# Layer-norm statistics computed inside the preceding layer, and one of two returned-row sums computed on GpSimd

**Profile.** The page is one execution under the profiler, slowest core; times in us unless marked ns, Lnnn a source line. Parts: engine busy times, 40 slices in busy tenths (PEclk is TensorE's granted clock), DMA queues, the critical chain, the costliest instruction groups (busy, mean ns, idle before and its releaser), DMA issues. The chain is left out here.

```text
span 1583.5 us, 21598 instructions
## 1 busy us (share of the span) xinstructions
PE 1387.3 (88%) x7738; PEld 781.9 (49%) x7738; DVE 996.3 (63%) x1930; ACT 637.3 (40%) x1354; POOL 407.1 (26%) x424
## 2 busy tenths in 40 slices
PE   4599997989599778976999999999999779878998
PEld 2133334666233356653666666676344346653443
DVE  6588984723678765244889999854444565543444
ACT  4555553422243442221777777643322203224221
POOL 2244442455200024532434433312200001123000
PEclk9599997899799969986999999999999898959999
DMA  4121104211243060130111111120000200020000
GB/s 109 40 75 36 34 11 160 81 28 34 94 120 96 23 240 15 33 129 13 32 31 28 28 28 28 28 78 1 0 1 0 68 9 1 2 70 0 7 7 13
DMA packets 44140, 72.46 MB, mean 46 GB/s; under 512 B 11205, under 2 KB 24102, under 8 KB 43262
## 3 DMA queue, kind: packets, MB, share of 16 engines
q1 hardware_dynamic: 41354, 65.96, 13.7%
q0 software_dynamic: 2688, 5.21, 1.2%
HBM read 48.57 MB, written 14.29 MB: 40 GB/s over the span
## 5 line engine op out<-in xcount | busy, mean ns | idle before, releaser
L1967 ACT ACTIVATE prob<-sc,nmax 128x512 f32<-128x512 f32 (+3 forms) x256 | 131.6, 525 | 13.6 <-DVE nmax L2016 12.9
L2028 DVE TENSOR_SCALAR prob<-prob,inv 128x512 f32<-128x512 f32 (+3 forms) x256 | 125.8, 543 | 3.4
L552 DVE TENSOR_TENSOR su<-sg,pu 128x512 f32<-128x512 f32 x78 | 53.6, 687 | 115.5 <-ACT sg L491 115.5
L2016 DVE TENSOR_REDUCE nmax<-sc 128x2 f32<-128x1024 f32 (+3 forms) x128 | 102.3, 820 | 34.8 <-PE sc L1918 33.5
L2394 ACT ACTIVATE pt<-st 128x512 f32<-128x512 f32 (+1 forms) x192 | 90.2, 522 | 81.1 <-PE st L2305 55.2
L1977 ACT ACTIVATE probT<-tp 128x1024 f32<-128x1024 f32 (+1 forms) x96 | 84.7, 882 | 85.5 <-PE tp L1928 85.5
L427 PE MATMUL po<-hid,Wd 128*128 128x512 f32 x208 | 110.6, 614 | 7.6 <-DVE hid L556 7.6
L416 PE MATMUL pa<-xnT,Wg 128*128 (+1 forms) x208 | 110.3, 612 | 4.8 <-ACT su L479 4.1
L491 ACT ACTIVATE sg<-pa 128x512 f32<-128x512 f32 x78 | 46.6, 597 | 164.2 <-PE pg L420 164.2
L417 PE MATMUL pu<-xnT,Wu 128*128 (+1 forms) x208 | 109.1, 607 | 0.0
L1914 PE MATMUL sc<-kT,qT 64*128 64x128 f32 (+3 forms) x512 | 96.5, 475 | 4.5 <-POOL qT L1997 4.5
(11 more groups left out here) (350 smaller groups left out, 2808.9 us busy)
## 6 DMA issues: line engine op xcount, KB each, us to landing
vb<-v_rows SPq DMA_DIRECT2D x32, 256.0 KB, 5.2
shifted<-plain SPq DMA_DIRECT2D x128, 64.0 KB
outbox<-zeros SPq DMA_DIRECT2D x8, 512.0 KB, 6.0
back<-outbox SPq DMA_DIRECT2D x8, 512.0 KB, 6.5
Wg<-in_ff_wg SPq DMA_DIRECT2D x2, 1792.0 KB
Wu<-in_ff_wu SPq DMA_DIRECT2D x2, 1792.0 KB
Wd<-in_ff_wd SPq DMA_DIRECT2D x2, 1792.0 KB
rows_in<-xn SPq DMA_DIRECT2D x8, 256.0 KB, 4.6
```

The costliest lines, as they stand in the source:

```text
L1967: ins = nc.scalar.activation(prob[:, s % 3, e, at:at + w], sc[:, s % 2, e, at:at + w], ACT.Exp, bias=nmax[:, s % 3, e, i:i + 1], accum_out ...
L2016: ins = nc.vector.tensor_reduce(nmax[:, s % 3, :, i], sc[:, s % 2, :, at:at + w], AX.X, ALU.max, negate=True)
L2028: ins = nc.vector.tensor_scalar(p, p, inv[:, s % 3, e, i:i + 1], None, ALU.mult)
```

**Timings so far.**

| what | before |
| --- | --- |
| median of 3 runs | 1585.14 us (1583.21 to 1586.24) |
| the profiled execution's own time | 1585.65 us |
| its span | 1583.5 us |
| PE, DVE, ACT, POOL busy | 88%, 63%, 40%, 26% |

**Computes.**

```python
def _layernorm(x, axis=-1, eps=1e-05):
    m = jnp.mean(x, axis=axis, keepdims=True)
    v = jnp.var(x, axis=axis, keepdims=True)
    return (x - m) / jnp.sqrt(v + eps)
...
    x = x + _L0_attn_a_ref(_layernorm(x, axis=-1), ...)   # layer 1, decayed attention
    x = x + _L0_ffn_ref(_layernorm(x, axis=-1), ...)      # layer 2, capacity experts
    x = x + _L0_attn_b_ref(_layernorm(x, axis=-1), ...)   # layer 3, recurrent
    x = x + _L0_ffn_ref(_layernorm(x, axis=-1), ...)      # layer 4, capacity experts
    x = x + _L1_attn_a_ref(_layernorm(x, axis=-1), ...)   # layer 5, multi-query attention
    x = x + _L1_ffn_ref(_layernorm(x, axis=-1), ...)      # layer 6, dense experts with gates
    x = x + _L1_attn_b_ref(_layernorm(x, axis=-1), ...)   # layer 7, retention
    x = x + _L1_ffn_ref(_layernorm(x, axis=-1), ...)      # layer 8, dense experts with gates
```

**Modification.** Statistics of batches 0 to 2 are computed in layers 3, 6 and 7, in the tail of their VectorE programs, for the norms of layers 4, 7 and 8; behind layer 7 those three batches are also normalised there, on GpSimd. Behind layers 2 and 4, GpSimd adds the two returned rows of batches 1 to 3 to each other, and VectorE adds that sum to X. The fused projection of layer 1 is replaced by `project_add`, a block of its own that goes tile by tile. Some ScalarE tables are loaded early, and the first matmuls of the dense expert layers wait for two weight loads in place of five.

```diff
-class RowProjection:
-    (transposes, copies, products and sums of one batch inside norm_transpose)
+class Ahead:
+    BATCHES = B - 1
+    def count(self, own, b):
         for t in range(TPB):
+            ins = self.nc.vector.bn_stats(self.stats[:, b, t, :], self.X[:, b * TPB + t, :])
+        own.link(ins)
+    def spread(self, own, b):
+        for t in range(TPB):
+            ins = self.nc.vector.bn_aggr(self.mv[:, b, t, :], self.stats[:, b, t, :])
+        own.link(ins)
+        self.nc.vector.tensor_scalar(self.ve[:, b, :], ...).then_inc(self.var_ready.sem, 1)
+    def root(self, act, b): ...        # ScalarE Sqrt
+    def invert(self, dve, b): ...      # VectorE reciprocal
+    def normalise(self, pool, b): ...  # GpSimd, four tiles
+
+def project_add(nc, S, X, Y, W, ident, KT, bias_row=None, ones_row=None):
+            transposes(0)
+            for n in range(NT):
+                if n + 1 < NT:
+                    transposes(n + 1)
+                pe.wait_ge(copied.sem, copied.at(n + 1))
+                if n >= 2:
+                    pe.wait_ge(added.sem, added.at(n - 1))
+                for k in range(KT):
+                    ins = nc.tensor.matmul(op[:, n % 2, 0:P], yT[:, n % 2, k * P:(k + 1) * P], W[:, k, :], ...)
+                ins.then_inc(ready.sem, 1)
...
 norm_transpose, VectorE:
+            if ahead is not None:
+                ahead.count(own, B - 1)
+                if not NORMALISED:
+                    finish(0)
+                ahead.spread(own, B - 1)
+                for b in range(max(NORMALISED, 1), B):
+                    finish(b)
...
 RowsReturned:
     def sums(self, dve, own, b):
+        if b in self.JOINED:
+            dve.wait_ge(self.joined.sem, self.joined.at(self.JOINED.index(b) + 1))
+            own.link(self.nc.vector.tensor_tensor(X_b, X_b, back_0b, ALU.add))
+            return
+    def join(self, pool, b):
+        if b in self.JOINED:
+            pool.wait_ge(self.returned[b].sem, self.returned[b].at(16))
+            self.nc.gpsimd.tensor_tensor(back_0b, back_0b, back_1b, ALU.add).then_inc(self.joined.sem, 1)
...
 routed_experts, VectorE, last batch (layer 6), out of the loop:
+                    if counting and 1 <= f <= 2 * Ahead.BATCHES:
+                        (ahead.count, ahead.spread)[(f - 1) % 2](own, (f - 1) // 2)
 retention_heads, VectorE:
+                if late(t, 6) is not None:
+                    dve.wait_ge(added.sem, added.at(2 * late(t, 6) + 2))
+                    ahead.count(own, late(t, 6))
+                    ahead.spread(own, late(t, 6))
+                if late(t, 7) is not None:
+                    ahead.invert(dve, late(t, 7))
 recurrent, VectorE:
+                    if s >= SLOTS and q < Ahead.BATCHES:
+                        ahead.count(own, q)
+                        ahead.spread(own, q)
 mixed_model:
-                feed = attention_decay(...)
+                attention_decay(...)      # ends with project_add
```

More of the change, by code:

```diff
@@ L101, in stand_alone, with norm_transpose @@
     engine.sem_inc(signal.sem, 1)
-def norm_transpose(nc, S, X, xnT, ident, twice=False, gain=None, shift=None, xn=None, logits=None, Wr=None, load=None, pad=None, came=None, here=None, feed=None):
+def norm_transpose(nc, S, X, xnT, ident, twice=False, gain=None, shift=None, xn=None, logits=None, Wr=None, load=None, pad=None, came=None, here=None, feed=None, ahead=None):
     scale, offset = (1.0 + EPS, EPS * EPS) if twice else (1.0, EPS)
@@ L108, in norm_transpose @@
         room = Room(nc, ctx)
-        if xn is None:
+        if xn is None and not (ahead is not None and ahead.normalised):
             xn = room.sb("xn", [P, NT, P], F32)
-        stats, mv = room.sb("stats", [P, 2, TPB, 6]), room.sb("mv", [P, 2, TPB, 2])
-        ve, sd, rs = room.sb("ve", [P, B, TPB]), room.sb("sd", [P, B, TPB]), room.sb("rs", [P, B, TPB])
+        if ahead is None:
+            SLOTS, NORMALISED = 2, 0
+            stats, mv = room.sb("stats", [P, SLOTS, TPB, 6]), room.sb("mv", [P, SLOTS, TPB, 2])
+            ve, sd, rs = room.sb("ve", [P, B, TPB]), room.sb("sd", [P, B, TPB]), room.sb("rs", [P, B, TPB])
+        else:
+            SLOTS, NORMALISED = B, ahead.normalised
+            stats, mv, ve, sd, rs = ahead.stats, ahead.mv, ahead.ve, ahead.sd, ahead.rs
+            if NORMALISED:
+                xn = ahead.xn
         tp = room.ps("tp", [P, B, T], F32)
@@ L129, in _, with finish @@
             own = Steps(dve, S["dve"])
+            def finish(b):
+                dve.wait_ge(std_ready.sem, std_ready.at(b + 1))
+                nc.vector.reciprocal(rs[:, b, :], sd[:, b, :]).then_inc(rs_ready.sem, 1)
+                dve.wait_ge(rs_ready.sem, rs_ready.at(b + 1))
+                normalise(nc.vector, b, range(TPB - POOL_TILES)).then_inc(norm_ready.sem, 1)
+            if ahead is not None:
[5 more added lines that the diff above has]
+                    finish(b)
+                own.close()
+                return
             if feed is not None and feed.apart:
@@ L185, in _ @@
                 pad(pool)
-            for b in range(B):
+            joins = feed is not None and not feed.apart
+            if joins:
+                feed.join(pool, 1)
+            for b in range(NORMALISED, B):
+                if joins and b + 2 < B:
+                    feed.join(pool, b + 2)
                 pool.wait_ge(rs_ready.sem, rs_ready.at(b + 1))
@@ L205, in copy @@
                     nc.scalar.activation(dst, tp[:, b, :], ACT.Identity, bias=shift, scale=gain).then_inc(entered.sem, 1)
-            if feed is not None:
-                feed.copies(act, 0)
-                feed.copies(act, 1)
+            if ahead is not None:
+                for b in range(NORMALISED, B - 1):
+                    root(b)
+                copy(0)
+                root(B - 1)
+                for b in range(1, B):
+                    copy(b)
+                return
             root(0)
             for b in range(1, B):
-                if feed is not None and b + 1 < B:
-                    feed.copies(act, b + 1)
                 root(b)
@@ L242, in _ @@
                 score(B - 1)
-    for s in (var_ready, std_ready, norm_ready, rs_ready, pool_norm):
+    for s in (var_ready, std_ready, rs_ready, pool_norm):
         s.passed(B)
+    norm_ready.passed(B - NORMALISED)
     turned.passed(B)
@@ L254 @@
     apart = False
+    JOINED = (1, 2, 3)
     def __init__(self, nc, S, X, back):
         self.nc, self.X, self.back = nc, X, back
-        self.returned = [S[f"m_returned{b}"] for b in range(B)]
+        self.returned, self.joined = [S[f"m_returned{b}"] for b in range(B)], S["x_spread"]
     def enter(self, room, tp):
@@ L264, in products @@
         pass
-    def copies(self, act, b):
-        pass
     def sums(self, dve, own, b):
+        tiles = slice(b * TPB, (b + 1) * TPB)
+        if b in self.JOINED:
+            dve.wait_ge(self.joined.sem, self.joined.at(self.JOINED.index(b) + 1))
+            own.link(self.nc.vector.tensor_tensor(self.X[:, tiles, :], self.X[:, tiles, :], self.back[:, 0, tiles, :], ALU.add))
+            return
         dve.wait_ge(self.returned[b].sem, self.returned[b].at(16))
-        tiles = slice(b * TPB, (b + 1) * TPB)
         for choice in range(2):
             own.link(self.nc.vector.tensor_tensor(self.X[:, tiles, :], self.X[:, tiles, :], self.back[:, choice, tiles, :], ALU.add))
+    def join(self, pool, b):
+        tiles = slice(b * TPB, (b + 1) * TPB)
+        if b in self.JOINED:
+            pool.wait_ge(self.returned[b].sem, self.returned[b].at(16))
+            self.nc.gpsimd.tensor_tensor(self.back[:, 0, tiles, :], self.back[:, 0, tiles, :], self.back[:, 1, tiles, :], ALU.add).then_inc(self.joined.sem, 1)
     def close(self):
@@ L277, in close @@
             s.passed(16)
+        self.joined.passed(len(self.JOINED))
 class TurnedProjection:
@@ L310, in close @@
         self.ready.passed(B)
-class RowProjection:
[L315 to L325, removed]
-        for t in range(TPB):
[L327 to L338, removed]
-        for t in range(TPB):
[L340 to L358, removed]
@@ new lines, in project_add, with _, transposes @@
+def project_add(nc, S, X, Y, W, ident, KT, bias_row=None, ones_row=None):
+    with ExitStack() as ctx:
+        room = Room(nc, ctx)
+        yT = room.sb("yT", [P, 2, KT * P], F32)
+        tp = room.ps("tp", [P, 2, max(KT * P, 512)], F32)
+        op = room.ps("op", [P, 2, 512], F32)
+        turned, copied, ready, added = S["turned"], S["copied"], S["pready"], S["padded"]
+        block = ctx.enter_context(nc.Block())
+        @block.tensor
+        def _(pe):
+            def transposes(n):
+                if n >= 2:
+                    pe.wait_ge(copied.sem, copied.at(n - 1))
+                for k in range(KT):
+                    ins = nc.tensor.transpose(tp[:, n % 2, k * P:(k + 1) * P], Y[:, n, k * P:(k + 1) * P], ident[:, :])
+                ins.then_inc(turned.sem, 1)
+            transposes(0)
```

(95 more changed lines are left out.)

41 lines of the change are left out of this document (32 added, 9 removed).

**After the run.** Change in run time: -1.0%.

| what | before | after |
| --- | --- | --- |
| median of the comparison's runs | 1585.14 us (1582.59 to 1586.24, 5 runs) | 1566.57 us (1563.86 to 1574.58, 5 runs) |
| the profiled execution's own time | 1585.65 us | 1566.57 us |
| its span | 1583.5 us | 1564.7 us |
| PE, DVE, ACT, POOL busy | 88%, 63%, 40%, 26% | 88%, 64%, 41%, 27% |

The ratio is 0.9896, with a 95% interval of 0.9871 to 0.9921, so 12.5 to 20.4 us less.

The account below looks back on a forecast made before the run. Six norm stages between barriers were taken as bounding, each by its own chain, so shortening a chain shortens the kernel. Terms: 3 + 1.5 - 4.2 - 2.7 - 2.7 - 4 = -9.1 us, giving 1576 us, range 1569 to 1583.

Parts of the forecast that it names:

- The projection: Layer 1's output projection, split from layer 2's norm: 17.5 us and then 15.1 against 29.5 fused, about 3 us dearer.
- the price of a tile: Tile-by-tile projection of layer 1: estimated at 1.0 us for each of 16 tiles, plus 1.5 us of filling and barrier.
- The sums on GpSimd: Norms of layers 3 and 5, bound by VectorE: 0.70 us saved for each of three batches, 4.2 us together.
- Layer 4: Layer 4's norm and the recurrent tail: first transposes 1.2 us earlier, about 1 us of waits gone, table 0.5; 2.7 us.
- the early table: Loading a ScalarE table early, counted with layer 4's gain: 0.5 us gained.
- Layer 8: Layer 8's norm: can transpose at once, so its first wait of 3.5 us and some waits between go; 4 us gained.
- Layer 7: Layer 7's norm: follows VectorE without router products, so three batches of statistics less on its chain give about 2.7 us.
- Retention: Layer 7's retention: pays for the statistics in the VectorE stream, an estimated 1.5 us more.

**Why the prediction was right in its sign and too small.**

The forecast was 9.1 us less, with a range of 2 to 16 us less; the medians differ by 18.6 us (interval 12.5 to 20.4), and the stages in which the forecast saw a gain or a cost by 13.0 us in the two traces. The largest part of these 13.0 us, and by far the largest error of the forecast, is layer 1's output projection, taken out of layer 2's norm into a block of its own: 5.5 us less where 3 us more were forecast. Next comes layer 8's norm with 4.0 us. The 13.0 us alone would have given 1572 us, which is inside the range; the time fell below it with 5.8 us more, from stages where the change does little or nothing.

- **The projection.** It was forecast to cost 3 us more: 1.0 us for each of 16 tiles, 1.5 us of filling, then 15.1 us of norm. Projection and norm took 24.03 us where the fused stage took 29.51, and the same 24.03 with this part of the change alone, which made the kernel 1.3 to 9.0 us faster. The step that failed is the price of a tile: 0.48 us, not 1.0, an error of 8.3 us over 16 tiles. The norm's 15.1 us were right (15.15). The forecast does not say what its 1.0 us is made of, but it is what the tile's transpose, copy, product and addition add up to one after another (0.2, 0.3, 0.2 and 0.3 us in the trace, an estimate). The code starts the next tile's transposes ahead of this tile's product, so the engines work at once, and TensorE, the busiest, was busy for 0.48 us per tile. The clock is not the main reason: when TensorE stood idle ahead of the projection and so began it at 0.50, a tile cost 0.68 us there, still 0.32 less than forecast, and the stage took 25.79 us. In one other trace, with no such idle time put in, the clock was 0.54 over the stage's first 3.7 us, and the stage took 25.17. The fused form had two engines that waited for each other: for three batches of four VectorE was idle 3.7 to 4.6 us for the product, and for three TensorE 2.9 to 3.3 us for the normalised tiles, and its granted clock went from 0.74 (until 264.0) to 0.50. All stretches of granted clock in the eight traces (of the two kernels and six variants) are at one of two levels, 0.50 or 1.00, which is 1.2 or 2.4 GHz; a value between them is the mean of a window that holds both. The Trainium skill ("TensorE: Matmul & The Clock Gate", section "Part 1: The HAM clock gate") gives the same two levels, and the trace agrees with 0.50 and 1.00.

- **The sums on GpSimd.** They were forecast at 4.2 us less and gave 0.6 in the norms of layers 3 and 5. GpSimd did keep up at 1.25 to 1.26 us per sum, as the forecast had it. The step that failed is that it put the price for VectorE at nothing: VectorE's additions and multiplications wait for a GpSimd sum that runs beside them. In layer 3 a pair of additions took 2.44 us in place of 1.42, and normalising three tiles 1.97 in place of 0.89, together the 2.1 us that the sums saved there. With VectorE doing all sums again both went back to 1.42 and 0.89, and the two norms to 17.09 us. With one sum alone on GpSimd, another operation, 0.17 us by itself, took 0.86 and ended with it. The Trainium skill ("SBUF — State Buffer", section "SBUF: two separate sides") calls the port pair of the two engines an exclusive lock, held for the whole instruction by whichever starts first. The trace agrees for these operations; statistics beside a GpSimd sum took their usual 0.87 to 0.88 us, and VectorE's three tiles of normalising took 0.88 us beside GpSimd's normalising of one tile (0.79 us), so that did not hold them up, a difference that the page does not make. Whether the three sums help the kernel is open: without them it took 1570.4 us, with them 1566.6, and the intervals overlap.

- **Layer 4.** Forecast 2.7 us less, measured 1.58 in the norm and 1.18 in the recurrent layer ahead of it. The sum was right, its split partly by luck: the first transposes came 1.3 us earlier, as forecast (1.2), but of the waits behind them 0.3 us went, not 1. The recurrent layer was to gain 0.5 from the early table; it took 137.4 us in the two traces without that and the statistics, and 136.1 to 137.0 in the six with them, so 0.4 to 1.3 less.

- **Layer 8.** Forecast 4 us less, measured 4.02: right. With the statistics put back into layer 8's norm it took 15.15 us instead of 11.1, and the kernel 1574.6 us; that is 8 us above the whole change, and only 4.0 of them are this norm's. Retention took 136.0 us in that trace and 132.6 in the other, but 136.3 with the wait for layer 7's loads moved, where the statistics stay in it, so those 3.4 us are not shown to be theirs.

- **Layer 7.** Forecast 2.7 us less, measured 0.44. The step that failed is that this norm follows VectorE; it did so only down to a floor. From the block's start to the last copy it took 7.5 us, 10.96 before, so the chain did lose 3.4 us; but SyncE issues 19 loads in that block, which takes 9.6 us, and then waited 0.7 us for one. With that wait moved behind the norm the block still took 9.43 us and ended 0.45 us behind the last issue. Before, this train ended 1.6 us ahead of the last copy, and so did not show as a limit.

- **Retention.** Forecast 1.5 us more, measured 0.4; this stage took 129.6 to 136.3 us in the five traces with the statistics in it and 132.2 to 136.0 in the three without, so neither is shown. It goes with the granted clock of the stage: 0.88 at 129.6 us, 0.86 at 132.2 to 132.6, 0.84 at 133.9, 0.83 at 136.0 and 136.3.

Against the forecast these stages thus came 8.5 us lower in the projection, 3.6 higher in the sums and 2.3 higher in layer 7's norm, 1.1 lower in retention, and a tenth lower in the rest: 3.8 us in all. That the sum missed by no more is luck, since the second and third error took back most of the first. The remaining 5.8 us of the two profiles lie where nothing or little was changed, and most of them go with the clock. Layer 8's experts are 3.0 us longer in the trace of before alone, which was granted 0.50 for 12.5 us of them, where after was for 6.4; seven other traces, among them one with nothing but the projection changed, have 162.9 to 163.2 us. So these 3.0 us are not the change's. The experts of layers 2 and 4 vary from 122.5 to 124.9 us over the traces, in either kernel. Layer 5's attention took 340.9 to 341.9 us in the four traces with three sums on GpSimd and 342.6 to 343.8 in the four others, and its first 5 us ran at 0.71 after and 0.50 before; whether the sums do that is not settled. If they do, it is worth more (2.2 us between the two traces) than the 0.6 us that they save in the norms. The three variants that hold nearly all of the change (no sum on GpSimd, one sum, layer 7's loads awaited later) lay 13 to 16 us under the kernel before, which fits the 13.0 us of the stages better than the 18.6 us of the medians.

**What to carry to other kernels.**

Price a loop over tiles whose engines overlap by its busiest engine (here TensorE, 0.48 us per tile), not by the sum of the engines that a tile passes (1.0 us); and look, in a fused stage, for two engines that idle for each other in turn, since taking it apart can be the faster form. Work moved to GpSimd is not free for VectorE beside it: count a VectorE addition or multiplication that would overlap a GpSimd sum of two operands as ending no earlier than that sum. Before shortening a block's chain, read off what else ends in it, such as the last issue of a train of loads, and take that as the floor. And before a gain of some us is put down to a change, look whether stages that it leaves alone moved as much: here 5.8 of 18.8 us did.

**What the runs showed of the hardware.**

- GpSimd's addition of two blocks of 128x512 stretches even a small VectorE multiplication: one of four elements per partition went from 0.17 to 0.86 us, while statistics (0.87 to 0.88) and their aggregation were not stretched.
- SyncE takes about half a microsecond to issue one load: 19 of them took 9.6 us, more than layer 7's norm itself with three batches' statistics ready (7.5 us).
- At half of TensorE's clock, the loop of transpose, copy, product and addition slowed by 0.68/0.48, or 1.4, not 2.
